# Where GpSimd splits the experts' weights: one piece for every pair of heads, and table scatters behind the last pair

## Chip, cores and metric

One NeuronCore of one Trainium2 chip runs the whole program. The metric is the device time of one execution in microseconds (us); for the kernel before, three runs are shown. The profile is of one further execution of the same kernel.

## What is computed

Eight batches `b` of 512 rows with 256 features go through two blocks, each with a residual. The first is a dense layer whose weights depend on the batch, then causal attention with 16 heads of 16. The second is a dense layer pair with low-rank additions, then a mixture of eight experts in which each row takes its two best.

```python
x = x + _L0_attn_ref(_L0_cond_ref(x, itok_B_0_7, ...), W_Q, W_K, W_V, W_o)
x = x + _L0_ffn_ref(_L0_cond2_ref(x, itok_B_0_7, ...), w1, b1, w2, b2, w3, b3, gate_w, gate_b)

def _L0_attn_ref(x, W_Q, W_K, W_V, W_o):
    scores = jnp.einsum('bhqd,bhkd->bhqk', Q, K) / D_HEAD ** 0.5
    probs = jax.nn.softmax(scores + causal, axis=-1)
    out = jnp.einsum('bhqk,bhkd->bhqd', probs, V)
    return out.transpose(0, 2, 1, 3).reshape(B, S, D_MODEL) @ W_o

def _L0_ffn_ref(x, ...):                      # NE = 8 experts, TOP_K = 2
    topk_vals, topk_idx = jax.lax.top_k(softmax(x @ gate_w + gate_b), TOP_K)
    h = gelu(einsum('bse,neh->bsnh', x, w1) + b1)
    h = gelu(einsum('bsnh,nhk->bsnk', h, w2) + b2)
    expert_out = einsum('bsnh,nhe->bsne', h, w3) + b3
    return sum(topk_vals * (the two chosen rows of expert_out))
```

## The kernel before, in words

The program has two stages. The first is a row of nine rounds (`Round`): round `b` does the attention of batch `b` and, woven into it as fillers, the dense layers of batch `b-1`. The second stage runs the experts over 71 tiles of 128 sorted rows.

A round has an opening (queries, keys, values) and then steps. Heads are taken in eight pairs `g`, a pair in three chunks `u`. At each step TensorE (PE) makes one chunk of scores, for which VectorE (DVE) takes row maxima (L1433), and five steps later the transposed scores `st` of that chunk, which ScalarE (ACT) turns into `probs_t` by an exponential (L1177). Chunks `u=1` and `u=2` of a pair hold diagonal blocks. GpSimd (POOL) sets their masked triangles to zero in place: `allowed(rd, g, 1, ...)` and `allowed(rd, g, 2, ...)`, two affine selects each (L1608). I call them the first and the second triangle of a pair. Four times a round, after pairs 1, 3, 5 and 7 (four quads of heads), PE multiplies `probs_t` by the values; this product waits until all triangles of the quad's two pairs are done (`s_pmask`, L943), and PE takes its instructions in order.

POOL has a second task. The experts' weights (64 pieces of 128 x 512 numbers, 256 KB each) are split into a high and a low half in HBM, so that the second stage can read both. `load_piece(n)` (L1612) waits until both writes of the piece before have landed (`s_wsplit`), since `w_rest` is the only buffer, and issues the load. `split_piece(n)` (L1620) waits for the load to land, casts to `w_high` (L1625), subtracts in place (L1627), and issues two writes to `wsplit` (L1631). Four pieces go ahead of round 0. Within a round, an even pair ends with a load and an odd pair ends with the split of that piece, so four pieces go beside the eight pairs; four more go one behind the other after pair 7. Written by hand, this order is POOL's order: whatever waits there holds up all behind it.

A third task is `put` (L1634). For batch `q` it scatters the row numbers of a batch to `id_table` by eight indirect DMAs. They wait for `s_put`, which DVE gives at step 27 of round `q+2`. Before, batch `b-3` is put in round `b`, two scatters behind each odd pair, and the last three batches (5, 6, 7) behind all rounds. SyncE (SP) issues the other transfers of a round: `x1t` and `out` around the first pair, then the low-rank weights `at_raw`, `wb_raw`, `ao_raw` (L569 to L573).

Of the kernel before, what the change touches and what calls it, by code (L numbers as in the profile page):

```python
# [28 lines left out]
B, S, D = 8, 512, 256  # L29
# [14 lines left out]
NE = 8  # L44
# [10 lines left out]
PUTS = 2 * TB  # L55
# [8 lines left out]
W_PIECES = W_ALL // W_PIECE  # L64
# [4 lines left out]
PAIRS = HEADS // 2  # L69
# [50 lines left out]
LORA_STEPS = {14: (0, 1), 17: (1, 2), 20: (2, 3), 23: (3, 4)}  # L120
LOW_STEPS = {15: (0, 1), 18: (1, 2), 24: (2, 3)}
BASE_AT = {0: 0, 1: 1, 2: 2, 3: 3, 15: 4, 16: 5, 18: 6, 19: 7}
IN_STEPS = PAIRS // 2
FIRST_PIECES = 4


# [106 lines left out]
def build_kernel(nc, xT, x_cond_w, x_cond_b, itok, wq, wk, wv, wo, wi_t, wo_t, lora_at, lora_wb, lora_ao, lora_bo, lora_bt, wf_t,  # L233
# [9 lines left out]
    with outer:  # L243
# [3 lines left out]
        def sem(name):  # L247
            return outer.enter_context(nc.semaphore(name))
# [207 lines left out]
        s_pads = sem("s_pads")  # L456
        s_tile_c = sem("s_tile_c")
        s_hots = sem("s_hots")
        s_put = sem("s_put")
# [33 lines left out]
        def drained(eng, name, rd):  # L493
            i, k = rd.plan[name]
            eng.wait_ge(free[i], rd.start(i, k + 2))
# [216 lines left out]
        def _(pe):  # L712
# [151 lines left out]
            def turn(rd):  # L864
# [9 lines left out]
                for step in range(STEPS):  # L874
# [7 lines left out]
                    if score is not None:  # L882
                        g, u = score
                        if u == 0:
                            drained(pe, ("qs", g), rd)
                            drained(pe, ("ks", g), rd)
                        for half in range(2):
                            n = ("s", g, u, half)
                            vacant(pe, n, rd)
                            for c, (_, cols) in enumerate(query_tiles(u)):  # L890
                                mm(at(n, rd)[:, cols.stop - P:cols.stop], id_b[:, :], mask_b[:, :], start=(c == 0),
                                   stop=False, skip_group_check=True)
                        for c, (i, cols) in enumerate(query_tiles(u)):
                            for half in range(2):
                                n, r = ("s", g, u, half), STRIP * half
                                ins = mm(at(n, rd)[:, cols], q_sb[r:r + STRIP, g, i * P:(i + 1) * P],
                                         k_sb[r:r + STRIP, g, 0:(i + 1) * P], start=False, stop=True,
                                         skip_group_check=True)
                                if c == len(SCORE_CHUNKS[u]) - 1:
                                    done(ins, n, rd)  # L900
# [161 lines left out]
        def _(act):  # L1062
# [80 lines left out]
            def turn(rd):  # L1143
# [19 lines left out]
                for step in range(STEPS):  # L1163
                    if b is None:
                        for n_fill, piece in rd.fillers(step):
                            take(rd, n_fill, piece)
                        continue
                    _, late, m, quad, _, _ = work_at(step)
                    if late is not None:
                        g, u = late  # L1170
# [27 lines left out]
                    if p is None and step in BASE_AT:  # L1198
                        if step == 0:
                            act.wait_ge(s_mid, 16 * N_MID)  # L1200
                        if BASE_AT[step] == BASE_PIECES // 2:
                            drained(act, ("wg", 0), rd)
                        high, _, raw = base_piece(BASE_AT[step])
                        nc.scalar.copy(high, raw).then_inc(s_base_high, 1)
# [392 lines left out]
        def _(pool):  # L1597
# [3 lines left out]
            def allowed(rd, g, u, tiles):  # L1601

                drained(pool, ("st", g, u, 1), rd)
                at_0, at_1 = (PT_AT[kb] // P for kb in tiles)
                for half in range(2):
                    blocks = probs_t[:, (2 * g + half) % PT_SLOTS, :].rearrange("p (n c) -> p n c", c=P)
                    diag = blocks[:, at_0:at_1 + 1:at_1 - at_0, :]
                    ins = nc.gpsimd.affine_select(diag, diag, [[0, 2], [1, P]], ALU.is_ge, 0.0, base=0,  # L1608
                                                  channel_multiplier=-1)
                ins.then_inc(s_pmask, 1)  # L1610

            def load_piece(n):  # L1612

                b, piece = divmod(n, W_PIECES)
                cols = slice(piece * W_PIECE, (piece + 1) * W_PIECE)
                if n:
                    pool.wait_ge(s_wsplit, n * 32)
                pool.dma_start(w_rest[:, :], w_all[b:b + 1, :, cols].rearrange("o p n -> (o p) n")).then_inc(s_wpiece, 16)

            def split_piece(n):  # L1620

                b, piece = divmod(n, W_PIECES)
                cols = slice(piece * W_PIECE, (piece + 1) * W_PIECE)
                pool.wait_ge(s_wpiece, 16 * (n + 1))
                nc.gpsimd.tensor_copy(w_high[:, :], w_rest[:, :]).then_inc(s_whigh, 1)  # L1625
                pool.wait_ge(s_whigh, n + 1)
                nc.gpsimd.tensor_tensor(w_rest[:, :], w_rest[:, :], w_high[:, :].bitcast(F32), ALU.subtract  # L1627
                                        ).then_inc(s_wlow, 1)
                pool.wait_ge(s_wlow, n + 1)
                for part, src in enumerate((w_high[:, :].bitcast(F32), w_rest[:, :])):  # L1630
                    pool.dma_start(wsplit[b:b + 1, :, part, cols].rearrange("o p n -> (o p) n"), src  # L1631
                                   ).then_inc(s_wsplit, 16)

            def put(q, first, last):  # L1634

                if q < 0:
                    return
                if first == 0:
                    pool.wait_ge(s_put, q + 1)
                    if q == 0:  # L1640
                        pool.wait_ge(s_pads, 16)
                for i in range(first, last):
                    t, c = divmod(i, 2)
                    nc.gpsimd.indirect_dma_start(  # L1644
                        id_table, bass.IndirectOffsetOnAxis(ap=slot_id[:, q % 2, c, t:t + 1], axis=0),
                        route_sb[:, 2 * NE + q * TB + t:2 * NE + q * TB + t + 1], None,
                        bounds_check=NE * CAP - 1, oob_is_err=False).then_inc(s_id_put[q % 2], 16)
# [4 lines left out]
            for b in range(B):  # L1652
                rd = Round(b)
                for g in range(PAIRS):
                    allowed(rd, g, 1, (0, 3))
                    allowed(rd, g, 2, (1, 2))
                    n = FIRST_PIECES + b * W_PIECES + g // 2
                    if g % 2 == 0:
                        load_piece(n)
                    else:  # L1660
                        split_piece(n)
                        put(b - 3, g // 2 * PUTS // 4, (g // 2 + 1) * PUTS // 4)
                for k in range(W_PIECES - IN_STEPS):
                    n = FIRST_PIECES + b * W_PIECES + IN_STEPS + k
                    if n < NE * W_PIECES:
                        load_piece(n)
                        split_piece(n)

            for q in range(B - 3, B):
                put(q, 0, PUTS)  # L1670
            pool.wait_ge(s_block, 1)
            for landed in s_id_put:
                pool.wait_ge(landed, 16 * PUTS * (B // 2))
# [148 lines left out]
```

## Time and profile before

| | us |
|---|---|
| three runs: median (lowest to highest) | 1386.09 (1380.09 to 1388.15) |
| the profiled execution, its own time | 1383.24 |
| its span from first to last instruction | 1380.9 |
| PE busy in it | 1267.6 (92%) |
| POOL busy in it | 610.1 (44%) |

The nine rounds fill the first 890 us or so, the experts' tiles the rest. A round is counted here from the first row maximum of its first pair (DVE, L1433) to that of the next round; round 1 begins at 145.0 us, round 7 at 738.6 us. The time that PE waits matters in the rounds, since its instructions stand in one order for all tasks; POOL's waits matter only where PE waits for POOL.

### The profile page before, as it was taken

The numbers are of one execution on the slowest core, as the hardware profiler recorded it, in microseconds if no ns is written. First come the engines' busy times: TensorE is split into PE (matmuls) and PEld (weight loads), VectorE is DVE, ScalarE is ACT, GpSimd is POOL, SyncE is SP. The second block draws the span as 40 slices with busy tenths as digits, with TensorE's granted clock in tenths as the row PEclk, the third lists the DMA queues.
The fourth block names the chain that finished last, engine by engine and source line by source line (L and its number), as shares of the span: only waits on it lengthen the run. The fifth ranks groups of instructions, "written<-read, shape, count | busy, mean of one in ns | idle before, by whom it ended". The sixth has DMA issues, their size and how long they took to land.

```text
span 1380.9 us, 26539 instructions
## 1 busy us (share of the span) xinstructions
PE 1267.6 (92%) x8129; PEld 943.5 (68%) x8130; DVE 796.8 (58%) x1845; ACT 641.9 (46%) x1230; POOL 610.1 (44%) x929
## 2 busy tenths in 40 slices
PE   5888999999999999899999878199999999999997
PEld 3545666666656656566666557188888888888886
DVE  3564765666657656567666644255555555555553
ACT  4364564564654645554655632033433333334332
POOL 2333443443463563553544562334445444544442
PEclk9568999999999999999999989599999999999999
DMA  7112313313334434333333459286552225352221
GB/s 282 62 46 77 127 55 123 117 50 132 103 64 114 105 85 93 111 65 114 115 73 108 78 80 132 44 300 202 162 175 44 42 38 174 55 163 35 42 26 11
DMA packets 64973, 138.78 MB, mean 101 GB/s; under 512 B 13283, under 2 KB 35302, under 8 KB 64626
## 3 DMA queue, kind: packets, MB, share of 16 engines
q0 software_dynamic: 31072, 67.47, 20.5%
q1 hardware_dynamic: 33826, 70.32, 17.8%
q8 instruction: 46, 0.75, 0.3%
q14 instruction: 29, 0.24, 0.1%
HBM read 88.20 MB, written 51.54 MB: 101 GB/s over the span
## 4 chain that ended last, share of the span: by engine, by line
PE 62%; DMA 17%; POOL 8%; ACT 5%; issue 4%; DVE 4%; POOLq 0%; SPq 0%; DVEq 0%; ACTq 0%
PE bank L717 56%; DMA w_rest<-in_w_all 11%; DMA wsplit<-w_rest 6%; PE bank L1001 4%; POOL w_rest L1627 3%; ACT probs_t L1177 2%; DVE nmax L1433 2%; POOL id_table L1644 1%; ACT q_sb L1184 1%; POOL w_high L1625 1%; POOL wsplit L1631 1%; PE bank L993 1%; POOL probs_t L1608 1%; DMA id_table<-route_sb,slot_id 1%; ACT ot_sb L1193 0%
## 5 line engine op out<-in xcount | busy, mean ns | idle before, releaser
L1433 DVE TENSOR_REDUCE nmax<-bank 128x1 f32<-128x512 f32 (+3 forms) x512 | 221.0, 483 | 121.1 <-PE bank L717 119.6
L1177 ACT ACTIVATE probs_t<-bank 128x512 f32<-128x512 f32 (+1 forms) x384 | 181.2, 525 | 116.0 <-PE bank L717 115.7
L1215 ACT ACTIVATE g<-z 128x512 f32<-128x512 f32 x142 | 89.8, 632 | 268.6 <-DVE z L1559 268.6
L717 PE MATMUL bank<-wst,g1t_high 128*128 x568 | 182.1, 402 | 0.9 <-DVE g1t_low L1544 0.9
L1697 POOL DMA_INDIRECT out<-y_sb,sid x71 | 114.3, 1610 | 144.1 <-DVE y_sb L1580 58.9
L1608 POOL TENSOR_SCALAR_AFFINE_SELECT probs_t<-probs_t 128x256 f32<-128x256 f32 x256 | 98.0, 411 | 151.5 <-ACT probs_t L1177 151.1
L1559 DVE TENSOR_TENSOR z<-bank,b_sb 128x512 f32<-128x512 f32 x142 | 98.1, 691 | 66.9 <-PE bank L717 56.3
L717 PE MATMUL bank<-q_sb,k_sb 64*128 64x512 f32 (+3 forms) x512 | 92.8, 397 | 24.6 <-ACT probs_t L1177 15.4
L717 PEld LDWEIGHTS bank<-wst,g1t_high 128*128 128x128 f32 x568 | 101.5, 188 | 19.2 <-issue 1.1
L717 PE MATMUL bank<-wst,g2t_high 128*128 x568 | 110.2, 292 | 1.5 <-DVE g2t_low L1544 1.5
L717 PE MATMUL bank<-wst,g1t_low 128*128 x284 | 111.1, 391 | 0.0
L1625 POOL CAST w_high<-w_rest 128x512 fp32r<-128x512 f32 x64 | 39.8, 622 | 156.7 <-DMA w_rest<-in_w_all 156.6
L1687 POOL DMA_INDIRECT xg<-hrows,gid x69 | 73.1, 1060 | 59.2 <-POOL gid L1684 59.2
L717 PE MATMUL bank<-probs_t,v_sb 128*32 128x512 f32 (+3 forms) x1024 | 92.7, 511 | 6.2 <-POOL probs_t L1608 6.1
L717 PE MATMUL bank<-wst,xgt_high 128*128 x284 | 95.9, 419 | 1.3 <-DVE xgt_low L1544 1.2
L717 PE MATMUL bank<-k_sb,q_sb 64*128 64x512 f32 (+3 forms) x512 | 93.6, 403 | 0.0
L717 PEld LDWEIGHTS bank<-wst,g2t_high 128*128 128x128 f32 x568 | 86.9, 189 | 1.8 <-issue 1.7
L1001 PE MATMUL bank<-id_f,g 128*128 128x128 f32 x568 | 85.4, 273 | 2.4 <-ACT g L1215 2.2
L717 PEld LDWEIGHTS bank<-q_sb,k_sb 64*128 64x128 f32 x512 | 49.3, 197 | 54.5 <-ACT probs_t L1177 18.9
L1644 POOL DMA_INDIRECT id_table<-route_sb,slot_id x64 | 65.6, 1025 | 45.5 <-issue 33.4
L1627 POOL TENSOR_TENSOR w_rest<-w_rest,w_high 128x512 f32<-128x512 f32 x64 | 83.3, 1301 | 5.5
L717 PE MATMUL bank<-mask_b,id_b 128*128 128x128 bf16 x512 | 73.9, 231 | 12.1 <-DVE nmax L1433 10.7
(209 smaller groups left out, 2875.2 us busy)
## 6 DMA issues: line engine op xcount, KB each, us to landing
wst<-wsplit SPq DMA_DIRECT2D x8, 4096.0 KB, 14.2
w_rest<-in_w_all POOLq DMA_DIRECT2D x64, 256.0 KB, 3.0
wsplit<-w_high POOLq DMA_DIRECT2D x64, 256.0 KB
wsplit<-w_rest POOLq DMA_DIRECT2D x64, 256.0 KB
hrows<-h_sb SPq DMA_DIRECT2D x8, 528.0 KB, 9.3
x_in<-in_xT SPq DMA_DIRECT2D x8, 512.0 KB, 5.1
wb_raw<-in_lora_wb SPq DMA_DIRECT2D x8, 512.0 KB, 3.7
x1t<-in_xT SPq DMA_DIRECT2D x8, 512.0 KB, 4.2
```

Source lines behind the costliest of these rows:

```text
L717: return nc.tensor.matmul(*a, **k)
L1001: ins = nc.tensor.transpose(bank[bt][:, k * P:(k + 1) * P], g[:, k * P:(k + 1) * P], id_f[:, :])
L1177: taken(nc.scalar.activation(probs_t[:, (2 * g + half) % PT_SLOTS, S * u:S * u + width], at(n, rd)[:, 0:width], ACT.Exp), n, rd)
L1215: nc.scalar.activation(g[:, :], z[:, :], ACT.Gelu).then_inc(s_g, 1)
L1433: ins = V.tensor_reduce(nmax[:, g % 2, half, i:i + 1], at(n, rd)[:, cols], AX.X, ALU.max, negate=True)
L1559: V.tensor_tensor(z[:, :], bank[bl][:, :], bias[:, bass.ds(e, 1), :].rearrange("p o n -> p (o n)"), ALU.add).then_inc(s_z, 1)
L1608: ins = nc.gpsimd.affine_select(diag, diag, [[0, 2], [1, P]], ALU.is_ge, 0.0, base=0, channel_multiplier=-1)
L1625: nc.gpsimd.tensor_copy(w_high[:, :], w_rest[:, :]).then_inc(s_whigh, 1)
L1627: nc.gpsimd.tensor_tensor(w_rest[:, :], w_rest[:, :], w_high[:, :].bitcast(F32), ALU.subtract).then_inc(s_wlow, 1)
L1644: nc.gpsimd.indirect_dma_start(id_table, bass.IndirectOffsetOnAxis(ap=slot_id[:, q % 2, c, t:t + 1], axis=0), route_sb[:, 2 * NE + q * TB ...
L1687: nc.gpsimd.indirect_dma_start(xg[:, buffer, :], None, hrows, bass.IndirectOffsetOnAxis(ap=gid[:, 0:1], axis=0), bounds_check=B * S - 1, o ...
L1697: nc.gpsimd.indirect_dma_start(out_rows, bass.IndirectOffsetOnAxis(ap=sid[:, 0:1], axis=0), y_sb[:, buffer, :], None, bounds_check=B * S - ...
```

## The change

After each pair of heads a piece is loaded, and it is split between the first and the second triangle of the next pair. So eight pieces go beside the eight pairs of a round, and none is left for the stretch after pair 7. The piece that is loaded after pair 7 is split in pair 0 of the next round. In the last round pieces 60 to 63 are loaded, and the last split stands in pair 4. All eight scatters of batch `b-2` stand behind pair 7 of round `b` and the load there; batches 6 and 7 are put behind all rounds.

```diff
-IN_STEPS = PAIRS // 2
...
-            def put(q, first, last):
+            def put(q):
                 if q < 0:
                     return
-                if first == 0:
-                    pool.wait_ge(s_put, q + 1)
-                    if q == 0:
-                        pool.wait_ge(s_pads, 16)
-                for i in range(first, last):
+                pool.wait_ge(s_put, q + 1)
+                if q == 0:
+                    pool.wait_ge(s_pads, 16)
+                for i in range(PUTS):
...
                 for g in range(PAIRS):
+                    n = FIRST_PIECES + b * W_PIECES + g
                     allowed(rd, g, 1, (0, 3))
+                    if FIRST_PIECES < n <= NE * W_PIECES:
+                        split_piece(n - 1)
                     allowed(rd, g, 2, (1, 2))
-                    n = FIRST_PIECES + b * W_PIECES + g // 2
-                    if g % 2 == 0:
-                        load_piece(n)
-                    else:
-                        split_piece(n)
-                        put(b - 3, g // 2 * PUTS // 4, (g // 2 + 1) * PUTS // 4)
-                for k in range(W_PIECES - IN_STEPS):
-                    n = FIRST_PIECES + b * W_PIECES + IN_STEPS + k
                     if n < NE * W_PIECES:
                         load_piece(n)
-                        split_piece(n)
-
-            for q in range(B - 3, B):
-                put(q, 0, PUTS)
+                put(b - 2)
+
+            for q in range(B - 2, B):
+                put(q)
```

The order of the built programs shows it on POOL. Pairs 0 and 1 of round 1, before (each line of affine selects holds the four of one pair; `w_rest` is the loaded piece, `wsplit` the split weights in HBM):

```order
L1608 AFFINE_SELECT probs_t<-probs_t 128x2x128 x4
L1618 DMA w_rest<-in_w_all 128x512
L1608 AFFINE_SELECT probs_t<-probs_t 128x2x128 x4
L1625 CAST w_high<-w_rest 128x512
L1627 TENSOR_TENSOR w_rest<-w_rest,w_high 128x512
L1631 DMA wsplit<-w_high 128x512
L1631 DMA wsplit<-w_rest 128x512
```

The same place of the change, pair 1 of round 1 with what stands around it:

```order
L1607 AFFINE_SELECT probs_t<-probs_t 128x2x128 x2
L1617 DMA w_rest<-in_w_all 128x512
L1607 AFFINE_SELECT probs_t<-probs_t 128x2x128 x2
L1624 CAST w_high<-w_rest 128x512
L1626 TENSOR_TENSOR w_rest<-w_rest,w_high 128x512
L1630 DMA wsplit<-w_high 128x512
L1630 DMA wsplit<-w_rest 128x512
L1607 AFFINE_SELECT probs_t<-probs_t 128x2x128 x2
```

A load now stands between the triangles of every two pairs, and a whole split between the two triangles of every pair, ahead of the second one.

The end of pair 7 of round 3 on POOL, before: the split of that pair, two scatters, and the first of four pieces in a row.

```order
L1631 DMA wsplit<-w_rest 128x512
L1644 DMA id_table<-route_sb,slot_id 32768x1 x2
L1618 DMA w_rest<-in_w_all 128x512
L1625 CAST w_high<-w_rest 128x512
L1627 TENSOR_TENSOR w_rest<-w_rest,w_high 128x512
L1631 DMA wsplit<-w_high 128x512
L1631 DMA wsplit<-w_rest 128x512
```

The end of a round (2, the first with scatters) in the change, up to the first pair of the next:

```order
L1607 AFFINE_SELECT probs_t<-probs_t 128x2x128 x2
L1617 DMA w_rest<-in_w_all 128x512
L1642 DMA id_table<-route_sb,slot_id 32768x1 x8
L1607 AFFINE_SELECT probs_t<-probs_t 128x2x128 x2
L1624 CAST w_high<-w_rest 128x512
```

The four pieces in a row are gone; one load and eight scatters take their place.

## Rows read from the trace of the kernel before

**Rows 1.** The page: the span and each engine's busy time.
```profile
span 1380.9 us, 26539 instructions
...
PE 1267.6 (92%) x8129; PEld 943.5 (68%) x8130; DVE 796.8 (58%) x1845; ACT 641.9 (46%) x1230; POOL 610.1 (44%) x929
```

**Rows 2.** Waits of all engines: who waited for whom, us in total, times, longest.
```profile
POOL w_high L1625 <- DMA w_rest<-in_w_all: 156.6, 49, 10.4
...
POOL w_rest L1618 <- DMA wsplit<-w_rest: 98.6, 35, 6.9
...
PE bank L717 <- POOL probs_t L1608: 6.1, 2, 5.0
```

**Rows 3.** Windows: round 0, rounds 1 to 6 together, rounds 2, 5, 7.
```profile
core 0: us, PE busy (x) PEld busy (x) DVE busy (x) ACT busy (x) POOL busy (x), PEclk, DMA share, GB/s
31.70:145.00 113.30, 98.88 (x533) 59.32 (x533) 60.58 (x129) 55.33 (x105) 40.98 (x72) 0.70 0.18 65
145.00:738.60 593.60, 564.28 (x3939) 380.62 (x3938) 383.33 (x910) 336.00 (x642) 274.75 (x462) 0.98 0.34 96
243.00:339.40 96.40, 92.62 (x659) 63.14 (x658) 64.04 (x156) 55.97 (x107) 40.22 (x73) 1.00 0.31 101
536.50:642.10 105.60, 96.17 (x658) 64.20 (x657) 65.07 (x155) 55.97 (x107) 52.76 (x86) 0.95 0.37 100
738.60:815.00 76.40, 69.33 (x517) 46.00 (x515) 46.28 (x124) 42.01 (x81) 41.67 (x70) 0.96 0.36 85
```

**Rows 4.** Timeline of POOL after pair 7 of round 0: one piece and the next load.
```profile
133.98 0.54 POOL L1618 DMA_DIRECT2D w_rest<-in_w_all  x1 [2.37 <-DMA wsplit<-w_rest]
137.03 0.61 POOL L1625 CAST w_high<-w_rest 128x512 fp32r<-128x512 f32 x1 [2.51 <-DMA w_rest<-in_w_all]
137.73 1.28 POOL L1627 TENSOR_TENSOR w_rest<-w_rest,w_high 128x512 f32<-128x512 f32 x1
139.31 0.55 POOL L1631 DMA_DIRECT2D wsplit<-w_high  x1 [0.30 <-POOL w_rest L1627]
139.85 0.55 POOL L1631 DMA_DIRECT2D wsplit<-w_rest  x1
142.77 0.54 POOL L1618 DMA_DIRECT2D w_rest<-in_w_all  x1 [2.37 <-DMA wsplit<-w_rest]
```

**Rows 5.** Timeline of POOL: triangles of rounds 0 (first, last) and 2 (pairs 0, 7).
```profile
45.99 0.77 POOL L1608 TENSOR_SCALAR_AFFINE_SELECT probs_t<-probs_t 128x256 f32<-128x256 f32 x2 [0.25 <-ACT probs_t L1177]
...
115.77 0.77 POOL L1608 TENSOR_SCALAR_AFFINE_SELECT probs_t<-probs_t 128x256 f32<-128x256 f32 x2 [3.08 <-ACT probs_t L1177]
...
258.16 0.76 POOL L1608 TENSOR_SCALAR_AFFINE_SELECT probs_t<-probs_t 128x256 f32<-128x256 f32 x2 [3.84 <-ACT probs_t L1177]
...
306.61 0.77 POOL L1608 TENSOR_SCALAR_AFFINE_SELECT probs_t<-probs_t 128x256 f32<-128x256 f32 x2 [3.45 <-ACT probs_t L1177]
308.77 0.77 POOL L1608 TENSOR_SCALAR_AFFINE_SELECT probs_t<-probs_t 128x256 f32<-128x256 f32 x2 [1.39 <-ACT probs_t L1177]
```

**Rows 6.** Timeline of PE: products with the values, second and last of round 2.
```profile
282.97 2.36 PE L717 MATMUL bank<-probs_t,v_sb 128*32 128x512 f32 x32
...
311.10 2.36 PE L717 MATMUL bank<-probs_t,v_sb 128*32 128x512 f32 x32
```

**Rows 7.** Timeline of PE: first products of rounds 5 and 7.
```profile
567.93 4.11 PE L717 MATMUL bank<-probs_t,v_sb 128*32 128x512 f32 x32 [5.00 <-POOL probs_t L1608]
...
765.88 2.44 PE L717 MATMUL bank<-probs_t,v_sb 128*32 128x512 f32 x12 [1.09 <-POOL probs_t L1608]
```

**Rows 8.** Windows: the stretch around the first product of round 5.
```profile
564.71:571.53 6.82, 3.60 (x24) 1.37 (x28) 0.00 (x0) 0.00 (x0) 4.50 (x9) 0.50 0.15 48
```

**Rows 9.** Timelines of SP and of POOL in pair 0 of round 7.
```profile
758.13 0.34 SPq L571 DMA_DIRECT2D wb_raw<-in_lora_wb  x1
...
758.32 0.54 POOL L1631 DMA_DIRECT2D wsplit<-w_rest  x1
...
763.67 0.57 POOL L1618 DMA_DIRECT2D w_rest<-in_w_all  x1 [3.33 <-DMA wsplit<-w_rest]
```

**Rows 10.** Timeline of POOL behind all rounds: scatters of batch 6, first of batch 7.
```profile
842.94 0.98 POOL L1644 DMA_INDIRECT id_table<-route_sb,slot_id  x1 [14.54 <-issue]
844.23 0.98 POOL L1644 DMA_INDIRECT id_table<-route_sb,slot_id  x1 [0.30 <-issue]
...
865.02 0.98 POOL L1644 DMA_INDIRECT id_table<-route_sb,slot_id  x1 [12.10 <-DVE slot_id L1309]
```

## The prediction

> **What bounds the kernel now.** I read the page first: PE is busy for 92% of the span and POOL for 44% [rows 1], so an edit on POOL counts only where PE waits for POOL. The table of waits comes next. POOL itself waits long for its own transfers, 156.6 us for loaded pieces and 98.6 us for written ones, but PE waits only 6.1 us, in two waits, for triangles [rows 2]. So POOL's long waits are covered today. Cut into rounds by windows, round 2 takes 96.4 us at full clock and with PE busy for 92.62 us of it, which is the undisturbed round; rounds 1 to 6 together take 593.6 us, that is 593.6 - 6 x 96.4 = 15.2 us more than six such rounds [rows 3]. Round 5, at 105.6 us, holds most of that. There PE waited 5.00 us for a triangle, and the product behind the wait took 4.11 us [rows 7] where it takes 2.36 us elsewhere [rows 6]. The late triangles come from the pieces and scatters that stand ahead of them on POOL, and that is what the change rearranges. At best it gives back these 15.2 us and about 3 us in round 7.
>
> What matters more is how long one piece takes. With nothing beside it, POOL's timeline shows a closed circle [rows 4]: load issued at 133.98, cast 3.05 us later, second write issued 2.82 us after the cast, next load 2.92 us after that, as it waits for both writes to land. Load to load is 142.77 - 133.98 = 8.79 us. Nothing shortens the circle from outside, since there is one `w_rest` and load, split and writes each wait for the one before. Against this stands the pace of the pairs: in round 2 the first triangles of pair 0 and pair 7 begin at 258.16 and 306.61 [rows 5], so a pair takes 48.45 / 7 = 6.92 us.
>
> **The change part by part.**
>
> *One piece for every pair.* Before, two pairs (13.84 us) share one circle of 8.79 us, and it fits. Now every pair has one, and 8.79 is longer than 6.92: POOL falls behind by about 1.9 us a pair, and PE with it, as the product of a quad waits for all four triangles. From the first triangle of pair 0 to the last triangle of pair 7 POOL needs 0.76 (triangle; the piece of pair 0 was loaded a round ago), seven circles of 8.79, and from the last cast 2.82 + 0.55 for subtraction and writes and 0.77 for the second triangle: 66.4 us. Before, the last product of round 2 began 311.10 - 258.16 = 52.94 us after that triangle [rows 5, 6]. So it begins 13.5 us later. In a round that the pieces bound, these 13.5 us show as four waits, one before each product, and behind PE the next scores and the next round wait as well.
>
> *SP's transfers beside it.* The writes of pair 0 now fall where SP loads the low-rank weights. The one row that shows this meeting has the second write issued at 758.32, 0.2 us after `wb_raw`, and the next load at 763.67 [rows 9]: 5.35 us instead of 2.92, so 2.43 us more. I take it once a round: 15.9 us. The bounds are nothing, and both a load and a write slowed so, 4.86 us.
>
> *The clock behind a wait.* In round 5 the granted clock is 0.50 for 6.82 us around the wait and the product [rows 8], the lower of the two levels (1.2 of 2.4 GHz), and the product takes 4.11 - 2.36 = 1.75 us longer [rows 6, 7]. Behind the first three waits of a round such a loss only shortens the next wait, since POOL sets the time. Behind the fourth it stays. So 1.75 us a round, with bounds 0 and 3.5 (two such losses).
>
> Rounds 1 to 6: 6 x (96.4 + 15.9 + 1.75) = 684.3, against 593.6 before [rows 3]: **+90.7 us**. The 15.2 us that today's late triangles cost are thereby given back already.
>
> *Round 7* has splits in pairs 0 to 4 only. Through pair 3 POOL needs 0.76 + 3 x 8.79 + 4.14 + 2.43 = 33.7 us; the second product of round 2 began 282.97 - 258.16 = 24.8 us after its first triangle [rows 5, 6], so 8.9 us late. Pair 4 still has one split, and behind it POOL has time to catch up by pair 5. The run before already lost 1.09 us there by a wait [rows 7], and by the size in round 5 some 1.75 us of clock. **+6 us**; bounds 3.6 (no meeting with SP) and 10.
>
> *Round 0* is slow already, 113.3 us at a clock of 0.70 [rows 3]; its triangles reach from 45.99 to 116.54, 70.6 us [rows 5], and seven circles fit into that. **+1 us**, bounds 0 and 3.
>
> *Four pieces in a row behind pair 7 go away*, and eight scatters come. The pieces, 4 x 8.79 = 35 us, were covered in round 2 by the end of the round and the next opening. Eight scatters at 844.23 - 842.94 = 1.29 us each [rows 10] are 10.3 us, in the same stretch, behind a load that nobody needs before the next pair 0. I count them as nothing; without that cover they would hold up the next first triangle by at most 10 us. They wait for `s_put`, given three steps before the round's last product, so that wait is short.
>
> *The end.* Batches 6 and 7 are put as before; both wait for their slots (14.54 and 12.10 us idle in front) [rows 10]. Batch 5 moves ahead into round 7's end, where it stood in effect already. Nothing. The experts' tiles are not touched.
>
> **Sum:** 90.7 + 6 + 1 = 97.7 us on the profiled execution's 1383.24, so 1481; that execution stands 2.9 us below the median of the three runs, well within their spread. I forecast **1480 us**.
>
> By the bounds: at least 6 x 13.5 - 15.2 + 3.6 = 69 us, so 1452; at most 6 x (13.5 + 4.86 + 3.5) - 15.2 + 10 + 3 = 129 us, so 1512.
>
> **A rule that speaks for the change.** The Trainium skill, "DMA: Bandwidth & Descriptors", section "Rules for kernel authors", says to issue a DMA early, do other work, and wait for its semaphore late, so that the fixed cost overlaps. The change does this with every load. By that rule alone the loads would vanish, and the first rival below would hold. Rows 4 differ: the load can't be early, as it starts only when the writes of the piece before have landed.
>
> **The rivals.**
>
> *Faster: the transfers are hidden.* If a piece took no longer than a pair, POOL would never be late at the start of a round. The 15.2 us of rounds 1 to 6 and 2.8 us of round 7 come back. What stays is the split ahead of the second triangle: it now starts at 306.61 + 0.77 + 3.37 = 310.75 instead of 308.77, 2.0 us later, and the last product had 311.10 - 309.54 = 1.56 us to spare [rows 5, 6], so some 0.4 us in each of seven rounds. 1383.2 - 18 + 3 = 1368 us. It decides at a circle of 6.92 us, 1.87 below the rows'. For it: half of the wait on a load now has triangles under it. Against it: these triangles shorten nothing in the circle. 0.04.
>
> *Partly hidden.* The circle in the rounds is shorter than behind them, 7.2 to 8.3 us, by writes that land sooner. At 7.5 a round is 7 x 1.29 = 9.0 us better than above, so six rounds 54 us: 1426 us. Rows 4 show the quietest place of all, which speaks against it. 0.05.
>
> *Much slower: the clock stays low.* If four waits a round keep the granted clock where round 0 has it, 0.70 [rows 3], the work between first triangle and last product takes 52.94 / 0.70 = 75.6 us, longer than POOL's; with the first wait of some 5 us on top a round is 27.7 us longer: 1383.2 + 6 x 27.7 - 15.2 + 10 + 1 = 1545 us. For it: round 5. Against it: there the clock was back within 6.82 us. 0.07. The Trainium skill, "TensorE: Matmul & The Clock Gate", section "HAM oscillation — how this bites in real kernels", tells of a kernel in which each tile waits for a DMA and each next tile begins throttled, a price paid every time. By it this rival, or at least the 1.75 us, would hold; the row of round 5 agrees as far as a single wait goes.
>
> **How the numbers follow.** The forecast has 0.84: the circle is longer than a pair by rows that leave little room. It and the partly hidden case lie on the slower side, and so does the low clock: 0.84 + 0.05 + 0.07 = 0.96, of which I leave 0.02 to no change, where a measurement of this kernel can't tell (0.5%, about 7 us). The range takes the bounds, 1450 to 1512, without the rivals.
>
> **What the changed profile would show.** If this is right: PE's wait for triangles rises from 6.1 us to some 90 us in about 25 waits, four in each of rounds 1 to 6; casts in a round follow each other every 8.8 us; rounds 1 to 6 take about 114 us each; and the wait of the load for its writes grows. If second triangles come about 2 us after the exponentials and PE doesn't wait, the first rival holds. If rounds pass 120 us at a clock under 0.8, the third does. If POOL's first triangle of a round comes late behind the scatters, I costed them wrongly.

## The result and the profile after

The changed kernel takes 1477.65 us (median of 4 runs, 1469.53 to 1488.56); the kernel before, measured beside it, 1387.12 us (4 runs, 1380.09 to 1389.44). The ratio is 1.0657, with a 95% interval of 1.0575 to 1.0739. The forecast was 1480 us in a range of 1450 to 1512, with 0.94 on slower. The profiled execution took 1471.07 us.

The page of the changed kernel, span and busy time:

```profile
span 1468.6 us, 26539 instructions
...
PE 1290.1 (88%) x8129; PEld 953.2 (65%) x8130; DVE 795.9 (54%) x1845; ACT 642.1 (44%) x1230; POOL 611.4 (42%) x929
```

The span grew by 87.7 us [rows 1]. PE is busy for 22.5 us more of it with the same number of instructions, and POOL hardly at all: what was added is waiting, and slower work on PE.

Its table of waits:

```profile
POOL w_rest L1617 <- DMA wsplit<-w_rest: 122.5, 60, 6.6
...
POOL w_high L1624 <- DMA w_rest<-in_w_all: 91.9, 54, 6.5
...
PE bank L716 <- POOL probs_t L1607: 73.1, 27, 6.3
```

POOL itself waits less for transfers than before, 214.4 us instead of 255.2 [rows 2]; judged by that table alone the edit would look good. But now PE waits for POOL's triangles, 73.1 us in 27 waits instead of 6.1 in two.

Windows: round 0, rounds 1 to 6 together, round 2, round 7:

```profile
core 0: us, PE busy (x) PEld busy (x) DVE busy (x) ACT busy (x) POOL busy (x), PEclk, DMA share, GB/s
32.90:144.70 111.80, 95.25 (x533) 57.41 (x533) 58.55 (x129) 55.38 (x105) 44.61 (x77) 0.74 0.20 71
144.70:823.80 679.10, 590.88 (x3939) 392.57 (x3938) 385.22 (x910) 335.92 (x642) 286.24 (x472) 0.93 0.32 85
256.70:368.20 111.50, 98.12 (x659) 65.45 (x658) 65.17 (x156) 56.09 (x107) 48.95 (x80) 0.94 0.40 87
823.80:900.20 76.40, 65.96 (x497) 43.94 (x498) 43.78 (x119) 42.11 (x81) 32.11 (x58) 0.96 0.22 72
```

Against [rows 3] rounds 1 to 6 hold 85.5 of the 87.7 us. Round 2, the undisturbed one before, went from 96.4 to 111.5 us. The start and round 0 together lost nothing (32.9 + 111.8 against 31.7 + 113.3). No row maximum of a next round ends round 7; up to the start of its last product it takes 898.14 - 823.8 = 74.3 us, where it took 810.17 - 738.6 = 71.6, so it lost 2.8 us.

The timeline of POOL in round 2, pairs 0 and 1, then one whole circle in the middle, then the end of the round:

```profile
271.91 0.76 POOL L1607 TENSOR_SCALAR_AFFINE_SELECT probs_t<-probs_t 128x256 f32<-128x256 f32 x2 [40.91 <-ACT probs_t L1176]
272.62 0.60 POOL L1624 CAST w_high<-w_rest 128x512 fp32r<-128x512 f32 x1
...
275.46 0.54 POOL L1630 DMA_DIRECT2D wsplit<-w_rest  x1
276.00 0.78 POOL L1607 TENSOR_SCALAR_AFFINE_SELECT probs_t<-probs_t 128x256 f32<-128x256 f32 x2
280.04 0.56 POOL L1617 DMA_DIRECT2D w_rest<-in_w_all  x1 [3.26 <-DMA wsplit<-w_rest]
...
283.13 0.61 POOL L1624 CAST w_high<-w_rest 128x512 fp32r<-128x512 f32 x1 [1.75 <-DMA w_rest<-in_w_all]
...
300.64 0.61 POOL L1624 CAST w_high<-w_rest 128x512 fp32r<-128x512 f32 x1 [0.94 <-DMA w_rest<-in_w_all]
301.34 1.29 POOL L1626 TENSOR_TENSOR w_rest<-w_rest,w_high 128x512 f32<-128x512 f32 x1
302.92 0.56 POOL L1630 DMA_DIRECT2D wsplit<-w_high  x1 [0.30 <-POOL w_rest L1626]
303.48 0.54 POOL L1630 DMA_DIRECT2D wsplit<-w_rest  x1
304.02 0.78 POOL L1607 TENSOR_SCALAR_AFFINE_SELECT probs_t<-probs_t 128x256 f32<-128x256 f32 x2
306.40 0.57 POOL L1617 DMA_DIRECT2D w_rest<-in_w_all  x1 [1.60 <-DMA wsplit<-w_rest]
306.97 0.77 POOL L1607 TENSOR_SCALAR_AFFINE_SELECT probs_t<-probs_t 128x256 f32<-128x256 f32 x2
309.31 0.61 POOL L1624 CAST w_high<-w_rest 128x512 fp32r<-128x512 f32 x1 [1.57 <-DMA w_rest<-in_w_all]
...
339.00 0.78 POOL L1607 TENSOR_SCALAR_AFFINE_SELECT probs_t<-probs_t 128x256 f32<-128x256 f32 x2
342.14 0.56 POOL L1617 DMA_DIRECT2D w_rest<-in_w_all  x1 [2.36 <-DMA wsplit<-w_rest]
343.02 1.05 POOL L1642 DMA_INDIRECT id_table<-route_sb,slot_id  x1 [0.32 <-issue]
```

Cast to cast the circle takes 309.31 - 300.64 = 8.67 us, as behind the rounds of the kernel before [rows 4], and the triangles in it wait for nothing: they stand in line behind loads and splits. In pair 0 a circle takes 283.13 - 272.62 = 10.51 us. The first triangle of the round found its exponentials after 40.91 us of idle time, so nothing that stood behind the round before held it up.

The timeline of PE, the four products of round 2:

```profile
287.42 4.49 PE L716 MATMUL bank<-probs_t,v_sb 128*32 128x512 f32 x32 [4.28 <-POOL probs_t L1607]
...
304.94 2.36 PE L716 MATMUL bank<-probs_t,v_sb 128*32 128x512 f32 x32 [1.27 <-POOL probs_t L1607]
...
322.41 4.50 PE L716 MATMUL bank<-probs_t,v_sb 128*32 128x512 f32 x32 [2.77 <-POOL probs_t L1607]
...
339.92 2.36 PE L716 MATMUL bank<-probs_t,v_sb 128*32 128x512 f32 x32 [1.49 <-POOL probs_t L1607]
```

Four waits, one before each product. The last product begins 339.92 - 271.91 = 68.0 us after the first triangle, where it was 52.94. Two of the products take 4.5 us instead of 2.36, at the lower of the clock's two levels: from 286.55 to 293.37 us, around the first of them, the granted clock is 0.51. Only a slow last product would lengthen the round; the other two are made up for by the next wait, which ends when POOL is ready.

### The profile page after: what moved, and what is told of

Read it like the earlier page. It is cut to its first block, busy times and chain, and to the rows that moved or that the text cites. A ratio compares the mean times of both kernels' runs of the same rounds, so it can differ in the third digit from the quotient of the medians.

```text
span 1468.6 us, 26539 instructions
## 1 busy us (share of the span) xinstructions
PE 1290.1 (88%) x8129; PEld 953.2 (65%) x8130; DVE 795.9 (54%) x1845; ACT 642.1 (44%) x1230; POOL 611.4 (42%) x929
## 4 chain that ended last, share of the span: by engine, by line
PE 55%; DMA 23%; POOL 11%; issue 5%; DVE 3%; ACT 2%; POOLq 0%; SPq 0%; DVEq 0%; ACTq 0%
PE bank L716 50%; DMA wsplit<-w_rest 10%; DMA w_rest<-in_w_all 10%; POOL w_rest L1626 5%; PE bank L1000 4%; POOL wsplit L1630 2%; POOL w_high L1624 2%; DMA xg<-hrows,gid 2%; DVE nmax L1432 1%; ACT probs_t L1176 1%; PE bank L992 1%; POOL probs_t L1607 1%; DMA id_table<-route_sb,slot_id 0%; POOL id_table L1642 0%; DMA bc_sb<-in_cond_b 0%
## 5 line engine op out<-in xcount | busy, mean ns | idle before, releaser
L1607 POOL TENSOR_SCALAR_AFFINE_SELECT probs_t<-probs_t 128x256 f32<-128x256 f32 x256 | 101.1, 422 | 269.1 <-ACT probs_t L1176 268.4
L716 PE MATMUL bank<-probs_t,v_sb 128*32 128x512 f32 (+3 forms) x1024 | 112.4, 598 | 73.1 <-POOL probs_t L1607 73.1
L716 PEld LDWEIGHTS bank<-probs_t,v_sb 128*32 128x32 f32 x1024 | 43.8, 140 | 143.3 <-issue 140.5
L1680 POOL DMA_INDIRECT xg<-hrows,gid x69 | 73.1, 1060 | 60.4 <-POOL gid L1677 56.6
L1617 POOL DMA_DIRECT2D w_rest<-in_w_all x64 | 36.1, 565 | 129.5 <-DMA wsplit<-w_rest 122.5
```

The source lines that it names most:

```text
L716: return nc.tensor.matmul(*a, **k)
L1680: nc.gpsimd.indirect_dma_start(xg[:, buffer, :], None, hrows, bass.IndirectOffsetOnAxis(ap=gid[:, 0:1], axis=0), bounds_check=B * S - 1, o ...
```

## The experiments

The theory: the closed circle of one piece, longer than a pair, sets the time. Its rivals at this point: that the place of the split, ahead of the second triangle, does it; or that the scatters do. In the first four kernels one part of the change is made or undone alone. They share runs of the kernel before with a median of 1377.91 us (7 runs).

**The scatters alone.** The kernel before, with the eight scatters of batch `b-2` behind the four pieces in a row:

```diff
-                        put(b - 3, g // 2 * PUTS // 4, (g // 2 + 1) * PUTS // 4)
...
+                put(b - 2, 0, PUTS)
```

> The kernel before, with only its scatters moved: all eight of batch b-2 behind the four pieces that follow pair 7. The pieces stay as before, four beside the pairs. Theory (the circle of load, split and writes, 8.7 us, is longer than a pair, 6.9 us, and that alone costs the 85 us): this half of the change costs nothing. No scatter stands among the pairs any more, so the late triangles of rounds 3, 4, 5 and 7 go and 10 to 17 us come back: 1370 to 1378 us against 1387. Rival (the scatters in a row, 8 x 1.29 = 10.3 us, hold up the next round's first triangles): up to 10 us in each of rounds 3 to 7, so 1400 to 1437 us.

Measured: 1401.45 us, ratio 1.0203 (1.0132 to 1.0274). The theory missed. The rival's size is right, but only half of its mechanism is there: the first triangles of rounds 3 to 7 do come 5 to 8 us later in the round than in round 2, yet PE hardly waits for them, as its rows of the table of waits show:

```profile
PE bank L717 <- ACT probs_t L1177: 28.6, 28, 5.8
...
PE bank L717 <- POOL probs_t L1608: 0.8, 1, 0.8
```

PE waits for triangles for 0.8 us in all, and for ACT for 28.6 us, where it was 15.4 in the kernel before. The timeline of POOL behind the last scatter shows what was overlooked:

```profile
355.98 0.98 POOL L1644 DMA_INDIRECT id_table<-route_sb,slot_id  x1 [0.30 <-issue]
356.96 1.49 POOL L1608 TENSOR_SCALAR_AFFINE_SELECT probs_t<-probs_t 128x256 f32<-128x256 f32 x4
358.39 0.60 POOL L1618 DMA_DIRECT2D w_rest<-in_w_all  x1
359.00 1.49 POOL L1608 TENSOR_SCALAR_AFFINE_SELECT probs_t<-probs_t 128x256 f32<-128x256 f32 x4
374.30 0.61 POOL L1625 CAST w_high<-w_rest 128x512 fp32r<-128x512 f32 x1 [13.81 <-DMA w_rest<-in_w_all]
```

The load issued behind them lands 15.9 us later, where a quiet one takes 3.05 [rows 4]. Other transfers meet the same, as the page of transfers for 345 to 375 us shows (size, then us from issue to landing):

```profile
x1t<-in_xT SPq DMA_DIRECT2D x1, 512.0 KB, 10.5
```

Over the whole kernel before, the median of this load was 4.2 us. The other rounds bear it out: where SP issued the load just ahead of the first scatter (rounds 4 and 5) it took 4.5 and 4.4 us, beside or behind the second one (rounds 6 and 7) 7.9 and 9.9. ACT waits for its low-rank weights too (3.05 us in front of one cast), and rounds 3 to 6 take 102.5 to 105.3 us. How much of that came by way of ACT isn't worked out: in round 3 DVE and ACT also stood once for 5.2 and 3.9 us in a wait whose releaser isn't shown. That stays open.

**The pieces alone.** The changed kernel, with the scatters back two behind each odd pair:

```diff
-                put(b - 2)
...
+                    if g % 2:
+                        put(b - 3, g // 2 * PUTS // 4, (g // 2 + 1) * PUTS // 4)
```

> The changed kernel, with its scatters put back among the pairs (batch b-3, two behind each odd pair). Theory of the circle: at least the whole loss stays, since the pieces alone make it; writes that queue behind scatters lengthen some circles of rounds 3 to 7, so 1480 to 1530 us. Rival (the loss comes from the moved scatters): back to about 1390 us.

Measured: 1521.67 us, ratio 1.1051 (1.1004 to 1.1099), as the theory had it. The timeline of POOL, a pair with scatters ahead of it:

```profile
404.66 1.01 POOL L1643 DMA_INDIRECT id_table<-route_sb,slot_id  x1 [0.30 <-issue]
...
409.27 0.58 POOL L1630 DMA_DIRECT2D wsplit<-w_rest  x1
409.86 0.78 POOL L1607 TENSOR_SCALAR_AFFINE_SELECT probs_t<-probs_t 128x256 f32<-128x256 f32 x2
420.09 0.56 POOL L1617 DMA_DIRECT2D w_rest<-in_w_all  x1 [9.45 <-DMA wsplit<-w_rest]
```

Here the writes are caught: from the second write's issue to the next load pass 10.8 us instead of 2.92. PE's waits for triangles rise to 108.8 us. So, with the pieces moved, moving the scatters as well is worth 1.1051 - 1.0657, some 4 points of the ratio.

**The split behind both triangles.** In the changed kernel two lines change places:

```diff
+                    allowed(rd, g, 2, (1, 2))
                     if FIRST_PIECES < n <= NE * W_PIECES:
                         split_piece(n - 1)
-                    allowed(rd, g, 2, (1, 2))
```

> The changed kernel, with the split behind the second triangle instead of ahead of it; still one piece for every pair. Theory of the circle: the circle stays 8.7 us and POOL still falls behind; only the last split no longer stands ahead of the last triangle. By the rows, the last triangle of a round ends 65.0 us after the first begins, instead of 68.8, so rounds 1 to 6 gain 3 to 4 us each: about 1450 us. Rival (the place between the triangles is what costs): back to about 1385 us.

Measured: 1460.08 us, ratio 1.0597 (1.055 to 1.0644); rounds 1 to 6 take 671.4 us, PE waits 58.9 us for triangles. The rival, which put most of the loss on the place, falls: with one buffer the place is worth 7.7 us in the six rounds. That is 1.3 us a round, not the 3 to 4 that the theory gave. Over the six rounds the last product begins 12.1 us earlier than in the change, measured from the first triangle, but in rounds 2, 4, 5 and 6 it takes 3.7 to 4.5 us instead of 2.36, and some 4 us of the gain are lost behind it.

**The split between the triangles alone.** The kernel before, with the split of its odd pairs moved ahead of the second triangle:

```diff
+                    if g % 2:
+                        split_piece(n)
                     allowed(rd, g, 2, (1, 2))
...
-                        split_piece(n)
```

> The kernel before, with the split of each odd pair moved ahead of that pair's second triangle; still one piece for two pairs. Theory of the circle: a circle of 8.7 us fits into two pairs, 13.8 us, so only the place counts: a second triangle 2.0 us later, against 1.6 to 2.7 us that the products have to spare, 0 to 1 us in rounds 0 to 2 and 6, and up to 2 us more where scatters make triangles late already: 1387 to 1400 us. Rival (the place between the triangles is what costs): most of the loss, 1440 us or more.

Measured: 1407.28 us, ratio 1.0229 (1.0183 to 1.0275), between the two forecasts and inside neither. PE waits 26.8 us for triangles, 24 times. So the place is no trifle: alone it costs 2.3%, though behind the closed circle it nearly vanishes. Two causes cover each other, and each has to be taken away with the other gone.

The next three kernels do that (kernel before beside them: 1379.02 us, 13 runs).

**A second buffer.** The changed kernel, where the pieces loaded after pairs 0, 2 and 4 have a pair of tiles of their own, in space of `cond_low` that is free at that time. A load then waits only for the writes of its own buffer, and no longer closes the circle:

```diff
+SPARE_PAIRS = (0, 2, 4)
...
-                if n:
-                    pool.wait_ge(s_wsplit, n * 32)
+                landed, before = (s_wspare, spares(n)) if spare(n) else (s_wsplit, n - spares(n))
+                if before:
+                    pool.wait_ge(landed, before * 32)
```

> The changed kernel with a second pair of buffers for the pieces that are loaded after pairs 0, 2 and 4 (in the space of cond_low, which is idle during the pairs), so that their loads need not wait for the writes of the piece before. Order, number of pieces and scatters stay. Theory of the circle: POOL's own work for a pair is 5.5 us, below 6.9, so it no longer falls behind; what stays is the split ahead of the second triangle and one closed circle between pairs 6 and 7. Rounds 1 to 6 at 99 to 102 us instead of 113, together 1385 to 1405 us. Rival (eight pieces in a round cost this much in any form, by POOL's work or by their transfers beside the others): 1450 us or more.

Measured: a ratio of 1.0335 (1.026 to 1.0409), from runs of 1418.04, 1420.32 and 1434.21 us; a fourth, which took 2960.15 us, twice as long, is not in it. Higher than expected. The window of rounds 1 to 6, and PE's row of the waits:

```profile
142.00:772.10 630.10, 573.34 (x3939) 386.97 (x3938) 380.86 (x910) 335.94 (x642) 283.45 (x472) 0.97 0.34 92
```

```profile
PE bank L732 <- POOL probs_t L1625: 35.1, 22, 4.1
```

49 of the 85.5 us are back, and PE still waits. The timeline of POOL in pair 1 of round 2 tells for what:

```profile
267.45 0.56 POOL L1641 DMA_DIRECT2D w_rest<-in_w_all  x1
...
269.05 0.76 POOL L1625 TENSOR_SCALAR_AFFINE_SELECT probs_t<-probs_t 128x256 f32<-128x256 f32 x2 [1.03 <-ACT probs_t L1192]
272.99 0.61 POOL L1649 CAST w_high<-w_rest 128x512 fp32r<-128x512 f32 x1 [3.18 <-DMA w_rest<-in_w_all]
```

The load waits for no write any more, but the split stands for 3.18 us until it has landed, and the second triangle stands behind the split.

**A second buffer, and the split behind both triangles.** The last kernel with the two lines exchanged as above.

> The same second pair of buffers, and the split behind the second triangle. Theory of the circle, with the place as a second and small cost: both are gone, second triangles follow their exponentials again, and no four pieces or scatters stand ahead of a round's first triangles; rounds 1 to 6 at 96.4 to 98 us, 1365 to 1378 us in all, at or below the kernel before. Rival: as above, 1440 us or more.

Measured: 1378.7 us (10 runs), ratio 0.9985 (0.9965 to 1.0005): the time of the kernel before, with one piece at every pair and the scatters behind pair 7. The same two views:

```profile
145.90:738.50 592.60, 561.58 (x3938) 382.40 (x3937) 386.24 (x909) 335.55 (x642) 283.59 (x472) 0.99 0.32 97
```

```profile
PE bank L732 <- POOL probs_t L1625: 2.9, 2, 2.1
```

The four kernels make a square:

| ratio to before | split ahead of the second triangle | split behind it |
|---|---|---|
| one buffer | 1.0657 (the change) | 1.0597 |
| second buffer | 1.0335 | 0.9985 |

The circle costs 3.2 or 6.1 points, by where the split stands; the place costs 0.6 (less than the intervals can tell) or 3.5. For the scatters no net cost is left over.

**The scatters directly behind pair 7.** The kernel before, with its eight scatters ahead of the four pieces in a row, the place that they have in the change.

> The kernel before with only its scatters moved, now directly behind pair 7 and ahead of the four pieces, the place that they have in the change. In the run with the scatters behind the four pieces, the piece and the transfers of SP that met them in flight took 10 us and more instead of 3 to 4. Theory (the transfers that meet scatters in flight are what suffers, not POOL's issue time): here one load meets them and takes some 10 us longer, then four circles of 8.7 us reach past the next round's first triangles by about 10 us; SP's loads of the next round no longer meet scatters. Rounds 3 to 7 at 97 to 102 us: 1375 to 1395 us. Rival (any eight scatters in a row hold up the round): as in that run, about 1400 us.

Measured: 1431.82 us, ratio 1.0352 (1.0308 to 1.0395); missed. The timeline of POOL behind the scatters, and PE's row:

```profile
330.63 0.62 POOL L1618 DMA_DIRECT2D w_rest<-in_w_all  x1
351.01 0.60 POOL L1625 CAST w_high<-w_rest 128x512 fp32r<-128x512 f32 x1 [19.76 <-DMA w_rest<-in_w_all]
```

```profile
PE bank L717 <- POOL probs_t L1608: 51.0, 5, 14.1
```

One load stands 19.76 us, three more pieces queue behind it, and the first triangles of the next round come 11 to 21 us late. In the other rounds the load behind the scatters stands 10.6 to 16.5 us. In the change the load is issued ahead of the scatters (342.14 against 343.02), no piece stands behind them, and the cast that needs the load comes only at 384.07. Even a landing after 20 us would be in time there.

**Two pieces at the end of a round.** The kernel that matched, with pairs 6 and 7 relieved: nothing is loaded after pair 6 or split in pair 7, and behind pair 7 come a load, the scatters, the split and the next load. This was to win the 15.2 us that rounds 1 to 6 take above six undisturbed ones [rows 3] (kernel before beside it: 1377.01 us, 17 runs).

```diff
+                    if FIRST_PIECES < n <= NE * W_PIECES and g < PAIRS - 1:
...
+                    if n < NE * W_PIECES and g < PAIRS - 2:
...
+                if n < NE * W_PIECES:
+                    load_piece(n - 1)
                 put(b - 2)
+                if n < NE * W_PIECES:
+                    split_piece(n - 1)
+                    load_piece(n)
```

> The kernel of the run with the second pair of buffers and the split behind the second triangle, with its last closed circle taken out of the pairs too: nothing is loaded after pair 6 and nothing split in pair 7; behind pair 7 one piece is loaded, the scatters are issued, the piece is split, and the next is loaded. In the run before this, second triangles of pair 7 came 0.9 to 3.7 us late and the last product had 0.1 to 0.7 us to spare instead of 1.6. Theory: with this gone no triangle of pairs 6 and 7 is late, and rounds 1 to 6 come to 96.4 to 98 us: 1366 to 1376 us, below the kernel before by 3 to 12 us. Rival (what is left in the rounds are the dips of the clock, that come and go with any order): no difference from the kernel before, 1374 to 1386 us.

Measured: 1378.98 us (12 runs), ratio 1.0006 (0.9984 to 1.0028). Rounds 1 to 6:

```profile
142.90:735.80 592.90, 563.12 (x3938) 381.86 (x3937) 389.78 (x909) 335.25 (x642) 283.22 (x472) 0.99 0.41 97
```

PE doesn't wait for triangles any more, and the six rounds still take 592.9 us. The rival's outcome came, but not its reason alone. Round 5, which lost most to late triangles, does win: 100.5 us here and 98.6 in the run before, instead of 105.6. Other rounds lose as much: round 2, undisturbed before, takes 100.7 and 98.7 us instead of 96.4. One wait of PE has grown, for a copy by DVE that carries the reciprocals of the heads' sums; the kernel before had 1.7 us of it, in 4 waits:

```profile
PE bank L949 <- DVE rrep L1469: 6.9, 9, 1.3
```

Its longest stands in round 5, where DVE begins the copy while POOL subtracts for a split:

```profile
584.03 1.27 POOL L1651 TENSOR_TENSOR w_rest<-w_rest,w_high 128x512 f32<-128x512 f32 x1
584.28 1.30 DVE L1469 COPY rrep<-rinv 128x512 f32<-128x512 f32 x1
```

The kernel before made the same copy in round 2, with POOL idle, in 0.43 us:

```profile
290.32 0.43 DVE L1452 COPY rrep<-rinv 128x512 f32<-128x512 f32 x1
```

So a split beside every pair can slow DVE, and PE behind it. The run doesn't show that there was nothing to win; how the 592.9 us divide between this wait, dips of the clock and the rest stays open.

## Why the prediction held, and where its terms did not

- **The circle** was the right step. Behind pair 0 it repeats in the median every 8.75 us (8.66 to 10.32), against 6.92 for a pair, and the last product begins 68.0 to 69.1 us after the first triangle in five of six rounds (72.1 in round 3), where 52.94 + 13.5 + 2.43 = 68.85 was forecast. The rest of a round, ahead of the first triangle and from the last product on, takes 43.4 us in five of the six rounds, as in round 2 before, so the loss lies where the forecast put it. The square shows the circle as the cause, but together with the place of the split: opened alone it gives back about half of the loss (1.0335), with the split moved behind all of it (0.9985).
- **The sum** came closer than its terms. From one profiled execution to the other the time grew by 87.7 us, where 97.7 was forecast; that 1480 lies so near the median of 1477.65 is in part chance, as the profiled execution after the change stands 6.6 us below that median.
- **SP's transfers**: 2.43 us forecast for pair 0; the mean circle there took 11.08 us in the six rounds, 2.2 above the mean of the others (8.87). That SP's loads lengthen it is read from their time alone (in round 2 `wb_raw` is issued at 275.93, POOL's second write at 275.46); no run takes them away.
- **The clock term was mis-sized**: 6 x 1.75 = 10.5 us forecast, 2.1 seen. Slow products come often (all products take 112.4 us where they took 92.7), but mostly not as the last of a round; that one took 2.36 us everywhere but in round 6 (4.50). The length of the wait doesn't decide it: behind 3.67 us the last product of round 3 was fast, behind 1.01 us the third of round 6 took 3.83. Why the last ones were spared stays open. With round 3 slower by 3.4, rounds 1 to 6 came to 679.1 instead of 684.3 us. The rule of the Trainium skill, "TensorE: Matmul & The Clock Gate", section "HAM oscillation — how this bites in real kernels", tells of a kernel in which the work behind each wait begins throttled. The trace agrees in part: of the 24 products of rounds 1 to 6, all behind a wait, 18 took 3.5 to 4.5 us and 6 took 2.36. Nor did the loss add up, as it shortened the next wait, and the granted clock of the rounds was 0.93, not the 0.70 of the third rival.
- **Rounds 0 and 7**: +1 and +6 us forecast, about 0 and +2.8 measured.
- **PE's wait for triangles**: 90 us forecast, 73.1 measured. The rest of the lateness is in slower work on PE, which is busy for 590.88 us in rounds 1 to 6 where it was 564.28.
- **The place of the split** was the worst step. The first rival priced it at 0.4 us a round, as if the load had always landed when the split begins, and the sum put 2.82 + 0.55 us of split ahead of the last triangle. The runs put it at 1.3 us a round behind the closed circle and at (630.1 - 592.6) / 6 = 6.2 us without it. The sum hardly shows this, as the circle covers the place; but the rival at 1368 us was out of reach by this price: with the circle opened behind pairs 0, 2 and 4 and the split still ahead, the kernel took 1418 us or more.
- **The 15.2 us "given back"** held in the sum, where POOL sets the time of a round, but not as a price that any order without late triangles saves. With hardly any left the six rounds still take 592.6 to 592.9 us: round 5 gave back 5 to 7 us, and other rounds, with a longer wait for DVE among the causes, took as much.
- **The scatters** cost nothing that the square can tell, as forecast, but the bound of 10 us without cover, counted from their issues alone, was wrong: what follows them on the queue can stand twice as long.

## What to carry to other kernels

Before spreading a transfer chain evenly over small steps, close its circle on paper: with one buffer, load, work, write and landing add up, and if a step is shorter than the sum, every step waits, even where the same waits were covered before. The Trainium skill, "DMA: Bandwidth & Descriptors", section "Rules for kernel authors", says to issue early and wait late; the runs agree once a second buffer lets the load go early (1.0335), and in full only when what waits for it also stands behind the work that others wait for (0.9985). Where two causes cover each other, undoing one shows little: try the square.

## What the runs showed of the hardware

Small scatters in flight make other transfers slow. Behind eight of them, issued within about 10 us, 256 KB loads landed after 10.6 to 20.4 us in all ten places of the two kernels (358.39 to 374.30 and 330.63 to 351.01 are the two shown, to the cast) instead of 3.05, a 512 KB load of SP beside them after 7.9 to 10.5 instead of 4.2, and behind two of them a write held up the next load for 10.8 instead of 2.92 us. That SP's loads are slowed too shows that it is not POOL's issue alone; which resource they share was not tried.

A copy on DVE takes longer beside POOL's work on tiles: the copy of 128 x 512 numbers that took 0.43 us with POOL idle took 1.30 us when it began 0.25 us into POOL's subtraction (584.03 and 584.28), and 1.31 us in rounds 2 and 3 of the kernel with the second buffer and the split behind, each time beside the same subtraction. Why was not tried.
